# Engine programs as merges of lines by a table of letters, in place of a grid of slots

### Which function is being tuned?

```python
# layer 0
tgt1 = _layer_norm(tgt, g1, be1)
tgt = tgt + _self_attn(tgt1, mask, Wq, bq, Wk, bk, Wv, bv, Wo, bo)
tgt = tgt + (memory @ Wg.T + bg)
tgt1 = _layer_norm(tgt, g2, be2)
ff = jax.nn.relu(tgt1 @ W1.T + b1) @ W2.T + b2
return tgt + ff
...
# block-sparse attention of layer 1
block_repr = k.reshape(B, nb, BLOCK, D).mean(axis=2)
r = jax.nn.relu(block_repr @ r_w1.T + r_b1) @ r_w2.T + r_b2
keep0 = jax.nn.sigmoid(r[0, :, 0]) > 0.5
allowed = keep0[:, None] & keep0[None, :]
...
p = jax.nn.softmax(scores, axis=-1)
out = jnp.einsum('bhqk,bhkd->bhqd', p, vh)
```

### Which lines change?

The grid's loop is gone. For every engine there is a string in which each letter stands for the next step of one line: on TensorE `s` scores, `t` turn, `a` products, `u` start products of the weights, `b` pieces that build, `f` pieces that follow an attention, the larger ones in two halves. The other engines have such strings too (`h` high half, `e` exponential, `m` minimum, `l` low half, `n` statistics and norms, and so on). Within a line the order is that of the old schedule; only the merge is free. The strings were found by exchanging letters and judging each exchange on the durations of a trace. Some waits are added where the grid's order had stood for them, and ScalarE's hidden activations are split into two lines, `f` (sum and relu) and `g` (high half).

```diff
-EXP_LAG, TURN_LAG, SPLIT_LAG, AV_LAG, OUT_LAG = 1, 2, 3, 4, 5
...
+ORDER = {
+    "tensor": (
+        "uuububbuuubbubbubbssusstbutstsbbtautasbsatuasubsttaaasuattssatsstaaussttatsuasttasaatusattasastftabs"
...
+        "ftstfafaftfftsfffftafaaaffffffffffffffffffffffff"
+    ),
...
+    "vector": (
+        "nunuutbuunuunuuubuubutmmuummulbmlmlublulmmlmuusblmlumuslmmlulmmulmlsmllummlumlsulnmlmulnlmmtlttusmbm"
...
-FIRST_UNITS = (-9, -8, -7)
-UNIT_START = -5
-UNIT_SLOTS = 0.8
...
-TENSOR_ORDER = ["scores", "pieces", "turn", "products"]
...
-            add(end, "ffn0", b, (o["trc"], "trc"), (o["trc"] + 1, "outg"))
+            add(end, "ffn0", b, (o["trc"], "trc"), (o["outg"], "outg"))
...
+def pieces_of(engine, letter):
+    return [x[1:] for x in PIECES if acts_on(engine, *x[1:]) and line_of(engine, *x[1:3]) == letter]
...
-        def stream(first_steps, last_steps, piece):
-
-            for slot in range(FIRST_SLOT, LAST_SLOT + 1):
-                for step, lag in first_steps:
-                    if 0 <= slot - lag < HEADS:
-                        step(slot - lag)
-                for name, stage_name, b in pieces_at(slot):
-                    piece(name, stage_name, b)
-                for step, lag in last_steps:
-                    if 0 <= slot - lag < HEADS:
-                        step(slot - lag)
+        def in_order(engine, lines):
+
+            done = dict.fromkeys(lines, 0)
+            for letter in ORDER[engine]:
+                step, each = lines[letter]
+                step(*each[done[letter]])
+                done[letter] += 1
...
+            in_order("gpsimd", {"o": (outputs, groups)} | {x: (piece, pieces_of("gpsimd", x)) for x in "bnrkf"})
...
-            stream([(high, SPLIT_LAG), (exps, EXP_LAG)], [], piece)
+            in_order("scalar", {"h": (high, heads), "e": (exps, heads), "w": (load_unit, [(n,) for n in range(AHEAD, len(UNITS))]),
+                                "u": (split_high, units), "b": (piece, pieces_of("scalar", "b")),
+                                "t": (piece, pieces_of("scalar", "t")), "f": (hidden_sum, HIDDEN), "g": (hidden_high, HIDDEN)})
...
-            stream([(sums, OUT_LAG), (minimum, 0), (low_half, SPLIT_LAG)], [], piece)
+            in_order("vector", {"s": (sums, groups), "m": (minimum, heads), "l": (low_half, heads), "u": (split_low, units)}
+                     | {x: (piece, pieces_of("vector", x)) for x in "btnf"})
...
-            steps = dict(scores=(scores, 0), turn=(turn, TURN_LAG), products=(products, AV_LAG))
-            for slot in range(FIRST_SLOT, LAST_SLOT + 1):
-                for what in TENSOR_ORDER:
-                    if what == "pieces":
-                        for name, stage_name, b in pieces_at(slot):
-                            for half in range(2):
-                                piece(name, stage_name, b, half)
-                    elif 0 <= slot - steps[what][1] < HEADS:
-                        steps[what][0](slot - steps[what][1])
+            def halves(letter):
+                return [(*x, half) for x in pieces_of("tensor", letter) for half in range(1 + (x[0] in IN_HALVES))]
+
+            in_order("tensor", {"s": (scores, heads), "t": (turn, heads), "a": (products, heads),
+                                "u": (start_product, [x for x in units if x[0] in SP_OF]),
+                                "b": (piece, halves("b")), "f": (piece, halves("f"))})
```

More of the change, by code:

```diff
@@ L78 @@
 ROW_NORM = {"ffn0": 0, "mid": 2, "ffn1": 3}
-OFFSETS = dict(build=-2, norm=1, tr=2, q0=4, qk0=4, v=6, q1=8, qk1=9, mask=10, trc=7, tro=6, out=8, stats1=8,
-               norm1=9, tr1=10, up0=12, up1=13, down0=14, up2=15, down1=16, up3=17, down2=19, down3=21)
+OFFSETS = {'build': -2,
+ 'norm': 1,
+ 'tr': 2,
+ 'q0': 4,
+ 'qk0': 4,
+ 'v': 6,
+ 'q1': 8,
+ 'qk1': 9,
+ 'mask': 10,
+ 'trc': 7,
+ 'tro': 6,
+ 'outg': 8,
+ 'out': 8,
+ 'stats1': 8,
+ 'norm1': 9,
+ 'tr1': 10,
+ 'up0': 12,
+ 'up1': 13,
+ 'down0': 14,
+ 'up2': 15,
+ 'down1': 16,
+ 'up3': 17,
+ 'down2': 19,
+ 'down3': 21,
+ 'trc2': 1,
+ 'router': 3}
@@ new lines @@
+LAST_FFN = {'up0': 12, 'up1': 13, 'up2': 14, 'down0': 15, 'up3': 16, 'down1': 17, 'down2': 18, 'down3': 19}
+ORDER = {
+    "tensor": (
+        "uuububbuuubbubbubbssusstbutstsbbtautasbsatuasubsttaaasuattssatsstaaussttatsuasttasaatusattasastftabs"
+        "fsstbbffffbbastsaabtfabttffbsaffbfftssffstsafatsatfffstsabtaafatfstsaffstftsfbaabtafsfffstbaatbatfbs"
+        "fsfatfsfsfbtfbfastfsatbaatfffaffstfsatbsfstaafstsbtsatbstaaffstbbfastfffsttabasbfstaatsfftbaffsaasta"
+        "tsffbftsaftffsfafasatstffststaaffaatstffsbasttffffasstbaatbtssfabbfftastffsabfffatffsstffftaasstafft"
+        "safsftsfatbftsbastasffsatfftabbtasaasftbbfsfsttaffaatsftbstasfsfaftsffatafsfatfasftastfsfattfasbtsab"
+        "tsfaatfsabbssttabbasttbstaatbasaastbbtsstassattafbsabtsaftsftsbsatbattsaabsattsbstasbaatsstabtaastbs"
+        "atssftatbsbatstafsatfbsatasatstastatsbatasatsbbstsastabatsbatsstafststaasfafatttaasstfsbbffatsbsatfa"
+        "ftssbatftsaftffsatasftfatassbbftfsastafftastsfaffsttabsfftsbaatasbbtsatsatsabtsbasttasbbstaaatsfatst"
+        "sbabsataftfsbattbsasatfstastffstsfatfsfaafsfttaffftaatffassaffasttsfftstaasafstastffasttsatsaftasasf"
+        "ftstfafaftfftsfffftafaaaffffffffffffffffffffffff"
+    ),
+    "scalar": (
+        "wuwuwutwuubwwuwwuubwuuuwuwbwutwwwuueewhuebwehuhewbhehwuheuubuwehehweuhheuhwweeuheheuhwwheeuhuehewuhe"
+        "heheuhhtettbheebehehtbhftghefehgefheehgehfhehgebehheethethbheehhbttefghhfeheegbheehfhgefghheteheehhe"
+        "hbhettehebhehhbetehehftgheehefgehhfehgefehghehheeehhttebhehheehebthbefghftegehhefgehefghehhehtehtehb"
+        "heehehhbethebeefhgheheehftghhefgehefhgeehehhheteehhbeehebhhebhehtehehtheebhehehhetehbheeehhbehehtehh"
+        "eehebhheeehheehbtehhehebhehtehehehehehtehheebheheheehhbethheehehehteehbfhtehgehfehtehgheefheeghheebf"
+        "hgheehhetehheebhhebheehhtehetehheebhheehhetbehhehebhehethehefgehefghehhefghhfgeehheehheethehehehhete"
+        "hefghehfeghfeghhfgttfgfgfgfg"
+    ),
+    "vector": (
+        "nunuutbuunuunuuubuubutmmuummulbmlmlublulmmlmuusblmlumuslmmlulmmulmlsmllummlumlsulnmlmulnlmmtlttusmbm"
+        "lfnbmnlnltnbslmtmlmlmmlsmmllmllmsmmlblfmtltlmbsmlfnnlnlbntmmtbmllnsbmnlmmlmslblmmllmtmlsmlmlmflblttm"
+        "mslbmlfmnlmnlbntlnsmlmtlmmmlslmllmsmmllmmllfsmllttmlmblfmnsmlnbntmllmnbmmlllsmtmlmmlllsmfmltmlmtmlbl"
+        "smlfnlmnnbmtnsmllmbllmmlmlsmmlmltlsmlmmllfmllsmtmllmbfmnslbmlmlnbmllmtslltmmnlmmsllbmlmltmsmlblmnmfl"
+        "lmbmslltmlmmlmlsmbllmnmlmslmlbtmllmmlnbsmllmflmmlslmtlmltmmlsmlblmlmmlsmllmmtlmlsfnlmlnbmmtlmnbslmlm"
+        "ntlmlmlslmlmmltmmlslbmmllmmsllfmtlmlfmnblsmlnmlbmlmtlmlstmmllmslmlbmllmtbsmlflmnlmmnllmtmllmsmmlblsm"
+        "llllmsmmlmlfmlmlsmtlmlfmnlmlnmsltmlmmlslmlllsftfnntfffff"
+    ),
+    "gpsimd": (
+        "nbnkbrbkbboobonobonnbfbfokfrorfrrobonnrkfbnbfoffoobrbonnobfkfofrfobonrbnrfboffrfoobonnobfbrfrofofobo"
+        "nbobonbbobrrooobnbooborobnonrfobofbfofbonbrbooobrbnofofbofofronofffrofonr"
+    ),
+    "sync": (
+        "xmmkkkcxkxwcxkmkkmckmckkckkkckkkkckkkckckkkkkssss"
+    ),
+}
@@ L90 @@
 LAST = ("ffn1", 4)
-LAST_FFN = dict(up0=12, up1=13, up2=14, down0=15, up3=16, down1=17, down2=18, down3=19)
-FIRST_UNITS = (-9, -8, -7)
-UNIT_START = -5
-UNIT_SLOTS = 0.8
-def unit_slot(n):
-    return FIRST_UNITS[n] if n < len(FIRST_UNITS) else UNIT_START + int((n - len(FIRST_UNITS)) * UNIT_SLOTS)
-TENSOR_ORDER = ["scores", "pieces", "turn", "products"]
 ROUTER = ("rsums", "rkeys", "rmeans", "rhidden", "rscores", "rmask")
@@ L133, in schedule @@
         if a == 2:
-            add(first, "build2", b, (o["tr"] - 1, "trc"))
+            add(first, "build2", b, (o["trc2"], "trc"))
         add(first, f"build{a}", b, (0, f"stats{n}"), (o["norm"], f"norm{n}"), (o["tr"], f"tr{n}"), (o["q0"], "q0"),
@@ L142, in schedule @@
             add(first, "route", 0, (0, "stats2"), (o["norm"], "norm2"), (o["tr"], "tr2"),
-                *((o["tr"] + 1 + n, name) for n, name in enumerate(ROUTER)))
-            turned_at = first + o["tr"] + len(ROUTER)
+                *((o["router"] + n, name) for n, name in enumerate(ROUTER)))
+            turned_at = first + o["router"] - 1 + len(ROUTER)
         if a == 0:
-            add(end, "ffn0", b, (o["trc"], "trc"), (o["trc"] + 1, "outg"))
+            add(end, "ffn0", b, (o["trc"], "trc"), (o["outg"], "outg"))
         add(end, ("ffn0", "mid", "ffn1")[a], b, (o["tro"], "tro"), (o["out"], "out"))
@@ L155, in schedule, with acts_on, line_of @@
                 (f["down2"], "down2"), (f["down3"], "down3"))
-    for n, u in enumerate(UNITS):
-        at.append((unit_slot(n), "unit", u, n))
     return sorted(at, key=lambda x: x[0])
 PIECES = schedule()
[L162 to L168, removed]
+ACTS = {"tensor": ("tr", "trc", "tro", "q", "qk", "v", "outg", "out", "up", "down", "rkeys", "rhidden", "rscores"),
+        "scalar": ("tr", "trc", "tro", "qk", "v", "up", "rhidden"),
```

(146 more changed lines are left out.)

### What did one profiled run look like?

The page is one execution under the profiler, slowest core; times in us unless marked ns, Lnnn a source line. Parts: engine busy times, 40 slices in busy tenths (PEclk is TensorE's granted clock), DMA queues, the critical chain, the costliest instruction groups (busy, mean ns, idle before and its releaser), DMA issues.

```text
span 557.5 us, 13278 instructions; the slowest of 8 cores (547.1 to 557.5 us)
## 1 busy us (share of the span) xinstructions
PE 453.5 (81%) x4598; PEld 421.0 (76%) x4598; DVE 443.3 (80%) x1323; ACT 385.5 (69%) x888; POOL 194.5 (35%) x247
## 2 busy tenths in 40 slices
PE   3839979799699979979888778788779877988857
PEld 3739868699588878978878677677679766877847
DVE  2768998969889978988878999998885989678322
ACT  2337787588567668678667778787777877876513
POOL 2352412433444344425435323232344224411410
PEclk9966587889989979989989988998899989998959
DMA  6586761320230220220210413140411303000000
GB/s 179 152 150 177 154 141 42 88 66 6 54 96 20 68 67 2 59 76 1 69 47 2 106 30 96 30 110 16 108 27 52 96 12 95 15 21 1 1 20 19
DMA packets 56001, 35.88 MB, mean 64 GB/s; under 512 B 6016, under 2 KB 52096, under 8 KB 55936
## 3 DMA queue, kind: packets, MB, share of 16 engines
q1 hardware_dynamic: 51760, 27.44, 19.2%
q10 hardware_dynamic: 4176, 7.60, 5.5%
HBM read 13.53 MB, written 1.05 MB: 26 GB/s over the span
## 4 chain that ended last, share of the span: by engine, by line
PE 48%; DVE 25%; ACT 10%; issue 9%; DMA 4%; POOL 3%; SPq 1%; DVEq 0%; ACTq 0%; PEldq 0%; POOLq 0%
PE PT L935 9%; PE T L893 9%; PE T L895 8%; PE T L894 8%; DVE PL L711 5%; PE SC L924 4%; DVE xhat L738 4%; PE T L975 3%; PE AV L951 3%; DVE PR L691 3%; DVE bn L722 2%; ACT PR L569 2%; ACT hf L613 2%; DVE nmax L685 2%; PE T L873 2%
## 5 line engine op out<-in xcount | busy, mean ns | idle before, releaser
L556 ACT ACTIVATE PH<-PT 128x512 f16<-128x512 f32 (+1 forms) x208 | 117.0, 563 | 49.5 <-PE PT L935 48.5
L711 DVE TENSOR_TENSOR PL<-PT,PH 128x512 f16<-128x512 f32 (+1 forms) x208 | 133.8, 643 | 14.6 <-ACT PH L556 14.5
L935 PE MATMUL PT<-ident,PR 128*128 128x128 f32 x768 | 131.0, 294 | 14.0 <-DVE PL L711 10.8
L569 ACT ACTIVATE PR<-PR,nmax 128x256 f32<-128x256 f32 (+1 forms) x288 | 123.2, 479 | 5.2 <-DVE nmax L691 4.4
L935 PEld LDWEIGHTS PT<-ident,PR 128*128 128x128 f32 x768 | 97.1, 153 | 23.9 <-issue 19.2
L924 PE MATMUL SC<-KS,QS 96*128 96x256 bf16 (+1 forms) x416 | 82.6, 283 | 14.1 <-DMA KS<-parts 8.9
L893 PE MATMUL T<-XH,WH 128*128 128x256 f32 x232 | 76.8, 331 | 2.5 <-DVE XL L744 1.7
L951 PE MATMUL AV<-V,PH 128*128 128x49 bf16 x768 | 71.0, 190 | 7.8 <-DVE osum L704 7.7
L691 DVE CUSTOM_DVE_ANT_0 PR<-SC,mask_add 128x256 f32<-128x256 f32 x160 | 60.7, 416 | 13.7 <-PE SC L924 13.5
L894 PE MATMUL T<-XL,WH 128*128 128x256 f32 x232 | 70.4, 303 | 0.0
L895 PE MATMUL T<-XH,WL 128*128 128x256 f32 x232 | 70.0, 302 | 0.0
(11 more groups left out here) (131 smaller groups left out, 1105.9 us busy)
## 6 DMA issues: line engine op xcount, KB each, us to landing
QS<-parts SPq DMA_DIRECT2D x156, 64.0 KB, 2.8
KS<-parts SPq DMA_DIRECT2D x156, 64.0 KB, 2.7
X<-weights ACTq DMA_DIRECT2D x17, 256.0 KB, 4.6
ctx_tok<-ctx_in SPq DMA_DIRECT2D x9, 256.0 KB, 3.1
spare<-weights ACTq DMA_DIRECT2D x6, 256.0 KB, 5.1
hf<-weights ACTq DMA_DIRECT2D x6, 256.0 KB, 3.6
X<-x SPq DMA_DIRECT2D x5, 256.0 KB, 4.7
mask_add<-mask SPq DMA_DIRECT2D x5, 256.0 KB, 2.8
```

What stands on the lines that cost most here:

```text
L556: act.activation(PH[j % RING_T][:, blocks(a), :], PT[j % 2][:, blocks(a), :], ACT.Copy).then_inc(sem("p_high"), 1)
L569: ins = act.activation(probs, scored, ACT.Exp, bias=nmax[:, j % RING_P, qt:qt + 1], scale=-1.0)
L711: dve.tensor_tensor(PL[j % RING_T][:, at, :], PT[j % 2][:, at, :], PH[j % RING_T][:, at, :], ALU.subtract).then_inc(sem("p_low"), 1)
L935: ins = pe.transpose(PT[j % 2][:, block_of(kc, qt), :], PR[:, j % RING_P, qt, kc * P:(kc + 1) * P], ident[:, :])
```

### What were the times without the change?

| what | value |
|---|---|
| time, median of 3 runs | 558.24 us (557.0 to 559.37) |
| the profiled execution's own time | 559.26 us |
| its span on the slowest core (cores 547.1 to 557.5) | 557.5 us |
| PE busy | 453.5 us (81%) |
| DVE busy | 443.3 us (80%) |
| ACT busy | 385.5 us (69%) |
| POOL busy | 194.5 us (35%) |

### What was expected?

The prediction took the in-order programs as the bound from 160 to 240 us and VectorE from 320 to 400 us. From 558.24 us it took 28 us at transposes and 4 at first scores, less 4 for moved waits: 530 us, range 511 to 554.

### What happened to the run time?

Change in run time: -5.4%.

The time fell from 558.32 us to a ratio of 0.946 of it (95% interval 0.9394 to 0.9526), about 528 us. The median over the first four executions, 536.96 us, is higher since in two of them one die ran at a lower granted clock (0.81 to 0.87 on its cores, against 0.92 to 0.94 on the other die), while the other two took 529.61 and 529.81 us.

The account below looks back on a forecast made before the run.

Parts of the forecast that it names:

- the step that carried the sum: TensorE's transposes behind a layer norm: merged lines put two or three heads' turns and products ahead, saving 28 us.
- The transposes behind a norm: TensorE's largest named wait, 41.7 us in 21 waits behind layer norms; two thirds, 28 us, was to go.
- 4 us for waits that move to other places: Deduction from the predicted gain: 4 us of waiting was to reappear elsewhere.
- A wait that stands on two banks: TensorE's 10.8 us wait for VectorE's low half, on a ring of two banks; left out of the gain.
- The stretch where VectorE is full: From 320 to 400 us VectorE, busy 74.07 of 80 us, is the bound; little can be won there.
- The start: First scores wait 8.9 us for stacked keys; an earlier first build or other work there was to return 4 us.
- The tail: From 536 us, a chain of one batch's last feed-forward, TensorE busy 15.38 of 21.5 us; kept, no gain.
- The other side: Instructions too early stall in-order engines: 0.2 us more in each of 208 heads, about 572 us; slower had chance 0.15.

### Why the prediction came out

Predicted were 530 us (511 to 554); measured is a ratio of 0.946, about 528 us. The size and the side held, but the step that carried the sum held only in part: the wait that it counted did go, but not by the means that it named.

**The main cause.** The gain comes from the order of the engines' instructions alone, and what counts in it is that the orders of the engines, above all of TensorE and VectorE, fit one another. With the old order spelled in letters the kernel took 558.5 us, so the added waits have no part. TensorE's idle time fell from 104.1 to 72.1 us at the same work (busy 453.5 us, then 455.7), and 26.1 of the 29.7 us of span lie in the middle of the kernel. My reading of the wait rows is that fewer instructions that could run stand behind one that must wait. The gain did not split: with only the pieces (what builds queries, keys and values, and what follows an attention) at their new places among the heads' own steps the kernel took 571.8 us, with only those head steps in their new merge 645.8 us, with TensorE's or VectorE's head steps alone put back to the grid's cycle 588.6 and 589.8 us, and with ScalarE's 540.2 us. Part of these losses is not waiting: with only the pieces moved TensorE idled 95.1 us, less than before, and was busy 472.8 us, and why it was busy longer stays open. These runs show that the new programs pay only together; they don't single out one feature of the fit, and a mixture's loss doesn't say what the old order lacked.

**The transposes behind a norm.** The prediction took two thirds of TensorE's wait there, 28 of 41.7 us, as the gain, by head steps put ahead of them, and 4 us for waits that move to other places. In the new kernel the rows came out like that: the wait fell by 33.1 us to 8.6, and all other waits of TensorE went from 57.0 to 58.0 us. The step that failed is that head steps ahead of these transposes are enough for it. With 20 of the 23 transposes put one head later in the old order, and their high and low halves one head later on ScalarE and VectorE, the wait also fell, from 41.5 to 10.0 us. But TensorE's other waits rose from 54.1 to 88.4 us, among them those for VectorE's low halves of the probabilities, its sums behind the products and its low halves of a norm by 38.8, and the kernel took 569.3 us against 558.5: the waiting moved with the instruction. With only the pieces moved it was 8.0 us, and 81.9 in the other waits. With 13 of the transposes put back on TensorE alone in the new order, the wait was 13.4 us, the other waits 57.5, and the kernel took 536.3 us, a loss of about 8 us. So in the new order the saved wait counts, and I take it that the rest of that order, which the sum leaves out, keeps the other waits from growing. The 4 us for them had no row behind it; that they came to 1.0 us was luck.

**A wait that stands on two banks.** I left TensorE's 10.8 us for VectorE's low half aside, since it stands on a ring of two banks. In the new kernel it is 8.9 us, but with only the pieces moved it was 38.4 us and with only the transposes behind a norm and their halves moved 29.8 us: the order sets it within a wide span.

**The stretch where VectorE is full.** That little could be won from 320 to 400 us, where VectorE was busy 74.07 of 80 us, held: 92 matmuls of scores there before, 93 after, while the other three stretches from 160 to 480 us went from 203 to 224. The work that the kernel before did there, from the 220th of these matmuls to the 312th, took 80.5 us before and 82.2 after.

**The start.** I counted 4 us for the first scores. They came 6.1 us later instead (44.3 us, before 38.2); the scores' wait for stacked keys fell from 8.9 to 3.1 us, but more pieces and start products stand ahead of them. By 112 us that was made good, 56 matmuls of scores in both kernels, so the start gave next to nothing and not 4 us.

**The tail.** I took the tail, the last feed-forward, as unchanged; it gave 3.6 us: 38.1 us from the last scores to the end, before 41.7.

**The other side.** I priced a bad fit at 572 us. The danger was real and the price at the low end: of the six mixtures of the two orders, four took 572 to 646 us, and two (13 transposes or ScalarE's head steps put back) 536 and 540 us.

### What carries over to other kernels?

A wait row names the instruction at which an in-order engine stood, not the cause: before counting it as a gain, ask what the engine would meet next, and after the edit add up all waits and the busy time of the engine, as in the old order 41.5 us turned into 10.0 us there and 38.8 us more elsewhere. When several engines feed one another through rings of two or three buffers, order them together by measured durations; taking one engine's new order, or half of everyone's, can cost more than the whole brings (589 us and 646 us against 558 before and 528 after). Expect little from a better order in a stretch where one engine is nearly full: in the one here, with VectorE busy 74.07 of 80 us, the same work took 80.5 us before and 82.2 after.

### What did the runs show of the hardware?

VectorE's normalisation slowed down beside GpSimd. GpSimd and then VectorE around one norm of the kernel before, in order of time (start us, duration us):

```profile
212.57 1.29 POOL L486 TENSOR_TENSOR X<-X,R 128x512 f32<-128x512 f32 x1
213.82 1.32 POOL L508 TENSOR_TENSOR hl<-hf,hh 128x512 fp32r<-128x512 f32 x1
```

```profile
212.66 2.63 DVE L738 TENSOR_SCALAR xhat<-X,mv,rstd 128x256 f32<-128x256 f32 x2
```

Two instructions with a median of 0.408 us took 2.63 us together while GpSimd's two ran, and TensorE waited 1.24 us for them. The Trainium skill, "SBUF — State Buffer", section "Who interferes with whom", says that a two-port VectorE operation, such as tensor_scalar can be, and a GpSimd operation exclude one another for whole instructions; this trace agrees, by the 2.63 us beside the 1.29 and 1.32 us. Over the kernel the group went from 679 to 506 ns each, here of before and then of after:

```profile
L738 DVE TENSOR_SCALAR xhat<-X,mv,rstd 128x256 f32<-128x256 f32 x46 | 29.4, 679 | 2.8 <-POOL rstd L478 2.6
```

```profile
L809 DVE TENSOR_SCALAR xhat<-X,mv,rstd 128x256 f32<-128x256 f32 x46 | 21.3, 506 | 1.3 <-POOL rstd L540 1.3
```

That is 8.1 of the 14.8 us by which VectorE's busy time fell; 4.2 us of the rest are in the splits of the weights. How much of the 30 us hangs on it was not isolated: with only the pieces at their new places the group was at 542 ns, and that kernel took 571.8 us.

In the slower orders TensorE's busy time, in which at least one matmul is under way, was longer too: the same 4598 matmuls were busy 455.7 us at a mean granted clock of 0.922 in the kernel after, and 495.9 us at 0.865 in the kernel with the new merges at the old places. Idle time alone does not explain it: with ScalarE's head steps put back TensorE idled 87.8 us, more than the 72.1 of the kernel after, and was busy 449.8 us at 0.949. The mean lies between the two levels of 1.2 and 2.4 GHz, as a share of full speed; what made it fall was not tried.
